# Attention with a quantised linear layer: other steps for the side jobs

### Which function is being tuned?

```python
xn = layernorm(x)
q, k = rope(xn @ Wq.T + bq), rope(xn @ Wk.T + bk)
v = xn @ Wv.T + bv
scores = einsum('bhqd,bhkd->bhqk', q, k) * 8 ** -0.5
vals = einsum('bhqk,bhkd->bhqd', softmax(scores), v)
attn = vals @ Wo.T + bo
# both factors are scaled by 448 / max(abs), clipped and rounded to fp8
ffn = bfloat16((fp8(xn) @ fp8(Wf).T) * (x_scale * w_scale) + bf)
out = x + attn + ffn
```

### What was edited?

Three tables get other entries; no function changes. In even batches, `k0` moves from step 3 to 0, `out` from 2 to 1, `turn_values` from 5 to 2, `turn_heads` from step 1 of the batch after to step 5, and `v0` comes into step 7 (from step 0 of the odd batch that follows). In odd batches `v1` moves from 3 to 0, and `out`, `turn_values` and `turn_heads` move likewise. Step 3 has no job in either. In batch 0 the last two projections of q come one or three steps earlier, the pairs 13 to 15 stand in steps 1 to 3, and two jobs of batch 1 change order.

```diff
-EVEN = {1: ("turn_heads", -2), 2: ("out", -2), 3: ("k0", 4), 4: ("turn_maxima", 1), 5: ("turn_values", -1),
-        6: ("k1", 4)}
-ODD = {0: ("v0", 1), 1: ("turn_heads", -2), 2: ("out", -2), 3: ("v1", 1), 4: ("turn_maxima", 1),
-       5: ("turn_values", -1), 6: ("q0", 5), 7: ("q1", 5)}
+EVEN = {0: ("k0", 4), 1: ("out", -2), 2: ("turn_values", -1), 4: ("turn_maxima", 1), 5: ("turn_heads", -1),
+        6: ("k1", 4), 7: ("v0", 2)}
+ODD = {0: ("v1", 1), 1: ("out", -2), 2: ("turn_values", -1), 4: ("turn_maxima", 1), 5: ("turn_heads", -1),
+       6: ("q0", 5), 7: ("q1", 5)}

 FIRST_JOBS = {(-4, 2): ("q0", 0), (-4, 3): ("q1", 0), (-4, 4): ("k0", 0), (-4, 5): ("k1", 0), (-4, 7): ("q0", 2),
               (-3, 0): ("q1", 2), (-3, 1): ("k0", 2), (-3, 2): ("k1", 2), (-1, 1): ("largest_w", 0),
-              (-1, 4): ("turn_maxima", 0), (-1, 5): ("v0", 0), (-1, 6): ("v1", 0), (0, 0): ("pair", 13),
-              (0, 1): ("pair", 14), (0, 2): ("q0", 4), (0, 3): ("q1", 4), (0, 5): ("k0", 4), (0, 7): ("pair", 15),
-              (1, 1): ("weight8", 0), (1, 2): ("largest_x", 0)}
+              (-1, 4): ("turn_maxima", 0), (-1, 5): ("v0", 0), (-1, 6): ("v1", 0), (-1, 7): ("q0", 4),
+              (0, 0): ("q1", 4), (0, 1): ("pair", 13), (0, 2): ("pair", 14), (0, 3): ("pair", 15), (0, 5): ("k0", 4),
+              (1, 1): ("largest_x", 0), (1, 3): ("weight8", 0)}
```

### What does the profiler show before the change?

How to read it: one execution, slowest core, us unless ns; L and a number is a source line. 1 busy time by engine, 2 the same in 40 slices (tenths; PEclk the granted TensorE clock), 3 DMA queues, 4 the chain that set the end, 5 groups by cost and what they waited for, 6 DMA issues and landing times.

```text
span 475.9 us, 15147 instructions
## 1 busy us (share of the span) xinstructions
PE 424.3 (89%) x5006; PEld 175.7 (37%) x5006; DVE 405.0 (85%) x651; ACT 369.3 (78%) x814; POOL 314.4 (66%) x404
## 2 busy tenths in 40 slices
PE   2578988998999999999999899999999999999982
PEld 1243433433434343333433343434334344333331
DVE  5898999998898899888999889888989999999412
ACT  3787687888787878887878878887888888888870
POOL 5799594766677776766676667776677767633333
PEclk9985599999999999999999999999999999999996
DMA  7950513124141415141322414141415142320000
GB/s 207 269 176 2 156 56 115 57 68 134 60 135 54 127 33 155 45 150 49 113 86 68 132 55 133 45 131 35 155 45 155 47 128 76 90 59 13 13 12 22
DMA packets 69177, 43.60 MB, mean 92 GB/s; under 512 B 3731, under 2 KB 65686, under 8 KB 69142
## 3 DMA queue, kind: packets, MB, share of 16 engines
q1 hardware_dynamic: 68614, 42.88, 29.6%
q10 hardware_dynamic: 528, 0.26, 0.2%
HBM read 21.89 MB, written 17.30 MB: 82 GB/s over the span
## 4 chain that ended last, share of the span: by engine, by line
PE 55%; DVE 18%; ACT 11%; issue 9%; SPq 2%; DMA 2%; ACTq 1%; POOL 1%; DVEq 0%; POOLq 0%
PE ps_values L1078 17%; PE ps_cols L1047 16%; ACT probs L658 9%; DVE maxima L894 8%; PE ps_side L1103 5%; PE ps_side L1108 5%; PE ps_side L1148 4%; PE ps_side L1120 4%; PE ps_side L1142 2%; DVE inverse L904 2%; DVE largest L794 2%; PE ps_rows L1021 2%; DVE heads L910 2%; DMA xg<-in_L_attn_x 2%; DVE stats L760 1%
## 5 line engine op out<-in xcount | busy, mean ns | idle before, releaser
L894 DVE TENSOR_REDUCE maxima<-ps_rows 128x4 f16<-128x1024 f32 x256 | 308.6, 1227 | 26.0 <-PE ps_rows L1021 22.8
L658 ACT ACTIVATE probs<-ps_cols 128x512 f32<-128x512 f32 x512 | 278.3, 599 | 50.6 <-PE ps_cols L1047 48.2
L1078 PE MATMUL ps_values<-probs,v_pad 128*32 128x256 f32 x2048 | 163.8, 392 | 4.3 <-ACT valuesT L705 1.3
L1047 PE MATMUL ps_cols<-q_stack,k_stack 32*128 32x256 f16 x1024 | 135.7, 274 | 14.7 <-DVE maxima L894 5.0
L1021 PE MATMUL ps_rows<-k_stack,q_stack 32*128 32x256 f16 x1024 | 135.6, 281 | 1.7 <-DVE maxima L894 1.7
L565 POOL TENSOR_SCALAR x_magic<-x_magic 128x256 f32<-128x256 f32 x32 | 12.9, 404 | 104.4 <-DVE x_magic L943 55.4
L1047 PEld LDWEIGHTS ps_cols<-q_stack,k_stack 32*128 32x128 f16 x1024 | 41.6, 92 | 102.6 <-ACT probs L658 63.0
L1078 PEld LDWEIGHTS ps_values<-probs,v_pad 128*32 128x32 f32 x2048 | 41.2, 108 | 60.2 <-issue 59.4
L512 POOL TENSOR_TENSOR turned<-turned,table 128x512 f32<-128x512 f32 x32 | 40.8, 1274 | 6.2 <-ACT turned L676 5.8
L676 ACT ACTIVATE turned<-ps_side,bias_cols 128x256 f32<-128x256 f32 x64 | 30.2, 472 | 16.7 <-PE ps_side L1103 15.8
L1021 PEld LDWEIGHTS ps_rows<-k_stack,q_stack 32*128 32x128 f16 x1024 | 40.5, 93 | 5.9 <-issue 3.5
(11 more groups left out here) (104 smaller groups left out, 446.1 us busy)
## 6 DMA issues: line engine op xcount, KB each, us to landing
q_stack<-scratch_q SPq DMA_DIRECT2D x32, 256.0 KB, 3.3
k_stack<-scratch_k SPq DMA_DIRECT2D x32, 256.0 KB, 4.0
scratch_q<-parts SPq DMA_DIRECT2D x16, 256.0 KB, 2.5
scratch_k<-parts SPq DMA_DIRECT2D x16, 256.0 KB, 2.5
out<-result SPq DMA_DIRECT2D x32, 128.0 KB, 1.8
xc<-xnT SPq DMA_DIRECT2D x14, 256.0 KB, 2.4
scratch_q<-parts SPq DMA_DIRECT2D x16, 128.0 KB, 2.2
scratch_k<-parts SPq DMA_DIRECT2D x16, 128.0 KB, 2.2
```

Source lines behind the costliest of these rows:

```text
L658: nc.scalar.activation(probs[:, h % 8, :], ps_cols[:, h % 2, :], ACT.Exp, scale=SCALE)\
L894: v.tensor_reduce(to, ps_rows[u % 2][:], AX.X, ALU.max, negate=True).then_inc(rows_reduced, 1)
L1047: ins = mm(ps_cols[:, j, kt * SEQ:(kt + 1) * SEQ], k_stack[rows, buf, t, kt * P:(kt + 1) * P], q_stack[rows, buf, t, :], start=True, stop= ...
L1078: ins = mm(ps_values[32 * j:32 * j + 32, g * SEQ:(g + 1) * SEQ], v_pad[:, buf, kt, h, :], probs[:, h % 8, kt * SEQ:(kt + 1) * SEQ], start= ...
```

### How fast was the old version?

| what | value |
| --- | --- |
| time, median of three runs (lowest, highest) | 477.67 us (477.6, 477.82) |
| time of the profiled execution | 477.68 us |
| its span in the trace | 475.9 us |
| granted TensorE clock, mean | 0.965 |
| TensorE busy | 424.3 us, 89% of the span |
| VectorE busy | 405.0 us, 85% |
| ScalarE busy | 369.3 us, 78% |
| GpSimd busy | 314.4 us, 66% |

### What happened to the run time?

The kernel now needs 4.3% less time.

The changed kernel takes 456.85 us (456.54 to 458.16, four runs) against 477.75 us (477.6 to 478.33, four runs): a ratio of 0.9566, 95% interval 0.9545 to 0.9586. It is 20.9 us faster; the forecast was 465 us, a gain of 12.7 us from the 477.67 us of before. One kernel further down, with a free step added in the order of before, ran three of its eleven executions at a lower mean clock (0.94) in 485 to 486 us, and its time is the median of the other eight.

A forecast was written before the change was run, and what follows sets the result against it. Hand-overs between engines, not work, were taken to bound the middle at 12.91 us a batch. A net 0.4 us a batch over 31 batches, 12 us, led to 465 us, 80% range 455 to 477.

The forecast's parts named there:

- What bounds the middle: Periodic middle, 12.91 us a batch: no engine fills it, VectorE works about 12.1 us, and the rest is hand-over.
- The wait for `heads`: TensorE's wait behind the values' turning for VectorE's late read: 0.49 us a batch, should go with a free step there.
- The wait for `attn`: TensorE's wait, 1.9 + 1.0 + 0.5 us in eight batches: meets the sum of values' 0.27 us idle, shrinks in part.
- ScalarE's jobs in a row: Counted against the change: five or six ScalarE jobs in a row hand over at 1.48 us a step.
- the free steps of 1.30 us: Counted against the change: steps without a side job before, which ran in 1.30 us, fill up.
- the net term of 0.4 us a batch: Gains less losses in the middle: 0.4 us a batch over 31 batches, 12 us.
- VectorE's 12.1 us: VectorE's work per batch, summed from its operations' times, claimed to cap the gain at about 25 us.
- The way to the other side: VectorE's adjacent jobs delay maxima beyond two row buffers; TensorE, then ScalarE stall 0.3 us a batch: 487 us; slower 0.16.
- The start moves little, the tail nothing: Outside the middle: the start's rearrangement was to move little and the tail nothing; no size given.

### Why was the prediction right in direction and too small?

The main cause: ScalarE, which works its list in order, was idle for 2.35 us a batch and is idle for 1.28 us, with the same work, largely because the changed order no longer puts a large job of TensorE behind a short step. A step, two heads and at most one side job, is short (1.1 to 1.3 us) when that job is small or missing (a free step); TensorE then comes early to the next scores, waits for one of the two score buffers (0.38 us), and does the sum of values and the side job one after the other while ScalarE, its two exponentials done, waits for scores (0.77 us behind the values' turning before) or for the side job. Before, two batches held five such pairs of a short step and a long one (1.75 to 2.16 us). Now the output stands in the step in which ScalarE has the copy of `valuesT` as well (that step 2.05 to 1.68 us), the values' turning right behind it (1.97 to 1.67 us), and behind the one free step the smallest job, the maxima (1.47 us).

Of the changed kernel's gain of 20.9 us, putting a large projection job behind the free step took back 7.2 us, parting output and values by the free step 8.6 us, putting the free step inside ScalarE's row 9.8 us, and moving the output away from the copy, with the copy of heads put in its place, 11.2 us (its runs spread over 6.5 us). With a large job in the free step and step 6 free in its place, 18.8 us went: there TensorE also waits 0.86 us for VectorE's `heads`. These don't add up to 20.9, as each changes the steps beside it; how the gain divides between them is not settled, nor whether the output gains from the copy itself or from no longer standing behind the short step of the heads.

- **What bounds the middle: hand-overs, not work.** Right. ScalarE's busy time is 84.45 us in eight batches before and 86.55 after, so it even rose; what went is idle time, 18.82 to 10.21 us. The Trainium skill, "TensorE: Matmul & The Clock Gate", opening table, lists ScalarE's queue on this chip as a strict first-in, first-out one; the trace agrees, as no exponential passes a side job for which ScalarE waits (up to 0.53 us before).
- **The wait for `heads`, 0.49 us a batch, should go, as a free step stands behind the values.** The wait went, but by itself this was not the gain: a free step behind the values in the order of before, which takes the wait away too, ran in 479.2 us, ratio 1.0016 (0.9991 to 1.0041). In the new order, where the values stand right behind the output, the free step does keep a wait away: with a large job in it TensorE waited 0.86 us for `heads`, and that job's step took 1.95 instead of 1.68 us. The price was also misread: 0.41 us stands ahead of most side jobs' first weight load, whatever they follow (after the change, ahead of the values 0.41 in all eight batches); only what exceeds it, in the trace of before 0.17 us at 271.8 and 0.25 us at 258.6 us, can be a wait for VectorE.
- **The wait for `attn` meets the wait for the copy of `valuesT` and shrinks in part.** The place was right: the output and that copy now overlap. But the wait listed for `attn` stayed, 1.9 + 1.0 + 0.5 = 3.4 us in eight batches before and 3.3 after. The effect meant was TensorE's, the effect measured ScalarE's: the exponentials' wait for scores fell from 11.1 to 4.6 us in 100 us.
- **ScalarE's jobs in a row cost 1.48 us a step, and the free steps of 1.30 us fill up.** The length was about right, as the five steps of the row took 1.54 us on average. It was counted as a loss, and that is the step that failed: the net term of 0.4 us a batch measured 0.81 in the middle, and 0.66 over the 31 batches from the first output to the last. A free step is no gain by its length; with a large job behind it, the two take 1.1 + 1.96 us, and with the maxima 1.07 + 1.47.
- **VectorE's 12.1 us cap the gain at about 25 us.** Wrong as a bound. The changed period, 12.10 us, lies already at that figure, and VectorE is still idle for (96.76 - 90.55) / 8 = 0.78 us a batch. The sum took durations that overlap: three maxima in a row were recorded as 3.48 us, each starting 1.13 us after the one before, while one lasts 1.23. The Trainium skill, "Perfetto Trace Analysis", section "Summary: the profiler window per engine type", says that for VectorE and ScalarE the profiler's window runs until the write is acknowledged. The overlap in this trace agrees with that; which part of an operation overlaps is not shown by these runs.
- **The way to the other side: VectorE's two jobs in neighbouring steps hold up the maxima, 487 us.** It did not come: TensorE's idle time ahead of the scores by key, where the maxima were the releaser, fell from 5.0 to 2.0 us on the page.
- **The start moves little, the tail nothing.** The start moved by 0.1 us at the first output; from the last output to the end it is 4.3 us before and 4.4 after.

The measured time lies in the range of 455 to 477 us, and the gain is 1.6 times the one forecast: the direction and the family of causes were right, the size and the carrier were not.

### What carries over to other kernels?

Where two engines feed each other through two buffers, as here, don't balance their work over a batch but in each step: try the producer's largest extra job in the step in which the consumer has an extra job too, and the smallest behind a step that has none. To price such a move, compare step lengths and the idle time of the engine that works in order, not the waits listed for one hand-over. Take an engine's floor from its busy time in a window, where overlaps count once, and not from a sum of mean durations.

### What was not expected of the hardware?

Back to back, VectorE's maxima of 128x1024 started 1.13 us apart (three in 3.48 us) where one was recorded as 1.23 us, and ScalarE's exponentials 0.53 us apart (four in 2.16 us) where the mean of one is 0.60. A 0.41 us gap ahead of the first float32 weight load of a side job stood behind readers of either engine and where no releaser was named.
